# Attention with expert combine: the gathers of a pair of heads issued as two and two

## The edit

The four gathers of a pair stood together behind all splits of the pair. Now those of the pair's first tile stand behind the split of the even head's output weights, ahead of the split of the next even head's query weights, and those of its second tile stand behind the odd head's output split, ahead of the piece of the later layer's weights.

```diff
+                    def fetch(j):
+                        for m in range(PICKS):
+                            pool.indirect_dma_start(
+                                y_pick[m][:, j, :], None, y_dram,
+                                bass.IndirectOffsetOnAxis(slot[:, j, m:m + 1], 0)).then_inc(y_in, 16)
+
                     def split(i, more=True):
                         if not isinstance(i, int) or i > 0:
                             split_q(pool, i, 1)
                         split_o(i, 0)
+                        fetching = isinstance(i, int) and i < FETCH
+                        if fetching:
+                            fetch(2 * i)
                         if more:
                             split_q(pool, i + 1, 0)
                         split_o(i, 1)
+                        if fetching:
+                            fetch(2 * i + 1)
...
                     for i in range(FETCH):
                         split(i)
-                        for j in range(i * NT // FETCH, (i + 1) * NT // FETCH):
-                            for m in range(PICKS):
-                                pool.indirect_dma_start(
-                                    y_pick[m][:, j, :], None, y_dram,
-                                    bass.IndirectOffsetOnAxis(slot[:, j, m:m + 1], 0)).then_inc(y_in, 16)
```

More of the change, by code:

```diff
@@ L1115, in _ @@
                     FETCH = 4
+                    assert NT == 2 * FETCH
                     for u in range(2):
```

## The computation

```python
xn = layernorm(x)
# attention: an index picks 32 keys for each query, then 16 heads of 128
q = (xn @ wq).reshape(B, S, 16, 128); k = xn @ wk; v = xn @ wv
p = softmax(scores of q with the picked keys)
attn = (p @ v_sel).reshape(B, S, 16 * 128) @ wo
# experts: each token goes to its 2 best of 8 experts
out = zeros
for e in range(8):
    y = (silu(x @ w_gate[e]) * (x @ w_up[e])) @ w_down[e]
    out += combine[:, e:e+1] * y
x = x + attn + out
# second layer: a state-space scan and a sparse gated MLP, added to x
```

## Baseline

| | |
|---|---|
| time, median of 3 runs | 775.96 us |
| profiled execution, its own time | 778.15 us |
| its span | 776.5 us |
| granted TensorE clock, mean of the span | 0.966 |
| TensorE (PE) busy | 690.8 us, 89% |
| VectorE (DVE) busy | 594.7 us, 77% |
| ScalarE (ACT) busy | 430.1 us, 55% |
| GpSimd (POOL) busy | 329.5 us, 42% |

### One profiled run, no edit

One profiled execution on the slowest core, in us unless ns is written; L12 is line 12 of the kernel. 1 busy time (PEld: TensorE's weight loads), 2 busy tenths in 40 slices (PEclk: granted clock), 3 DMA queues, 4 the chain that ended last, 5 costly groups with the idle time before them and its releaser, 6 DMA issues. The chain is left out here.

```text
span 776.5 us, 14022 instructions
## 1 busy us (share of the span) xinstructions
PE 690.8 (89%) x3870; PEld 559.8 (72%) x3871; DVE 594.7 (77%) x1441; ACT 430.1 (55%) x962; POOL 329.5 (42%) x496
## 2 busy tenths in 40 slices
PE   3899999699999979999999899999865698888875
PEld 2788888466666657888888688888743487777765
DVE  6379898755555537788889698988752699999997
ACT  2276666422222225555565466666536788888872
POOL 6011164300010115566666455422231267777775
PEclk9999999899999999999999999999976799999999
DMA  7334364011111112222121111110000000000001
GB/s 245 97 122 168 104 225 165 21 41 41 41 54 41 35 55 68 69 81 68 42 61 47 42 41 54 44 41 27 0 1 0 1 1 1 2 1 2 1 1 55
DMA packets 34970, 42.80 MB, mean 55 GB/s; under 512 B 4720, under 2 KB 31152, under 8 KB 33904
## 3 DMA queue, kind: packets, MB, share of 16 engines
q1 hardware_dynamic: 32336, 35.21, 14.3%
q0 software_dynamic: 2592, 7.08, 2.7%
HBM read 33.10 MB, written 9.18 MB: 54 GB/s over the span
## 5 line engine op out<-in xcount | busy, mean ns | idle before, releaser
L1255 ACT ACTIVATE sc<-sc,nmax 128x128 f32<-128x128 f32 (+3 forms) x128 | 71.5, 559 | 47.9 <-DVE nmax L1304 47.8
L807 PE MATMUL ps<-ew,xT 128*128 x184 | 84.4, 602 | 0.7 <-ACT xT L840 0.4
L1881 DVE TENSOR_TENSOR_SCAN hs<-da,ps 128x512 f32<-128x512 f32 x64 | 74.2, 1197 | 0.0
L64 POOL TENSOR_SCALAR wq_h<-wq_raw 128x256 fp32r<-128x256 f32 x48 | 19.7, 410 | 116.4 <-PE ps L59 65.3
L1248 ACT ACTIVATE pT_h<-ps 128x128 fp32r<-128x128 f32 (+3 forms) x128 | 55.0, 430 | 21.2 <-PE ps L1186 18.5
L1304 DVE CUSTOM_DVE_ANT_0 sc<-ps,index 128x128 f32<-128x128 f32 (+3 forms) x128 | 61.7, 485 | 4.5 <-PE ps L59 0.8
L1318 DVE TENSOR_TENSOR pT_l<-ps,pT_h 128x128 fp32r<-128x128 f32 (+3 forms) x128 | 61.8, 485 | 3.5 <-ACT pT_h L1248 1.1
L1313 DVE TENSOR_SCALAR sc<-sc,rrec 128x128 f32<-128x128 f32 (+3 forms) x128 | 61.0, 476 | 4.6
L771 POOL DMA_DIRECT2D y_scratch<-e_y x22 | 12.0, 546 | 123.3 <-DVE e_y L870 123.3
L589 DVE SCALAR_TENSOR_TENSOR index<-irelu,small,index 128x128 f32<-128x128 f32 (+3 forms) x128 | 63.4, 553 | 0.8 <-ACT irelu L565 0.2
L57 PE MATMUL ps<-xnT_h,wq_h 128*128 128x512 f32 x128 | 54.4, 425 | 8.6 <-POOL wq_l L437 3.8
(11 more groups left out here) (243 smaller groups left out, 2188.4 us busy)
## 6 DMA issues: line engine op xcount, KB each, us to landing
ew<-in_L_experts SPq DMA_DIRECT2D x8, 1536.0 KB, 6.8
wq_raw<-in_L_attn_wq SPq DMA_DIRECT2D x32, 128.0 KB, 2.2
wo_raw<-in_L_attn_wo SPq DMA_DIRECT2D x32, 128.0 KB, 2.2
slots_scratch<-zero_row SPq DMA_DIRECT2D x1, 2944.0 KB, 10.7
xg<-slots_scratch SPq DMA_DIRECT2D x23, 128.0 KB, 2.0
y_scratch<-e_y POOLq DMA_DIRECT2D x22, 128.0 KB, 2.0
wq_raw<-in_L_attn_wq_idx SPq DMA_DIRECT2D x16, 128.0 KB, 2.2
xg<-in_L_mlp SPq DMA_DIRECT2D x8, 256.0 KB, 2.8
```

Source lines behind the costliest of these rows:

```text
L807: last = pe.matmul(ps[:, bank, :], xT[:, u, k, :], ewf[:, bass.ds(e * WE + (at + k * HE), HE)], start=k == 0, stop=k == KD - 1)
L1255: act.activation(pr[:, u, j, 0:width(j)], sc[:, u, j, 0:width(j)], ACT.Exp, bias=nmax[:, u, j:j + 1], scale=-1.0, accum_out=rowsum[:, u, j ...
L1881: dve.tensor_tensor_scan(hs[:, p % RH, k, :], da[:, p % RD, k, :], ps[:, DB + k, :], 0.0, ALU.mult, ALU.add).then_inc(s_scan, 1)
```

## Expected

TensorE was taken to set the pace in the four pairs with gathers, except for three waits on GpSimd's query split. Removing them gave 775.96 - 3 x 1.47 = 771.5 us, range 770.8 to 773.6.

## Measured

Change in run time: -0.28%.

The changed kernel takes 774.12 us (median of 22 runs) against 776.37 us of the kernel before, run beside it (22 runs): a ratio of 0.9972, 95% interval 0.9960 to 0.9985. It is faster, by 2.2 us (1.2 to 3.1), half of the 4.4 us forecast.

The account below looks back on a forecast made before the run.

Parts of the forecast that it names:

- The waits end: Odd heads' query projections: the split comes at least 2.23 us sooner, ending three TensorE waits worth 1.47 us each.
- The couple in the even head's idle time is nearly free: Ahead of the even head's query split: two gathers of about 2.23 us fit 2.45 us of GpSimd idle time.
- The stage then goes at 8.0 us a head: Attention's four pairs with gathers: with the waits gone, TensorE sets a pace of 8.0 us per head, giving 771.5 us.
- VectorE as a possible loss: After the odd heads' waits end, VectorE may become the next wait and part of the gain be lost; no size given.
- The way to a slower kernel: Middle gathers share DMA with the weight load; even heads' projections wait 1.5 us per pair: 782 us; slower, chance 0.03.

## Review

### Why the prediction was right in direction and wrong in size

**Measured outcome and main cause.** The kernel got 2.2 us faster (1.2 to 3.1) and not 4.4. The waits that the change aimed at are gone. About half of their worth is lost again, because the gathers now stand ahead of the piece of the later layer's weights: its cast and subtraction on GpSimd start 3.1 us behind the output split instead of 0.16, and fall on VectorE's scalings of the probabilities, which end only behind them and for which TensorE waits. The number that shows it: from the first query projection of attention to the eighteenth the changed kernel takes 136.0 us (mean of three traces) and the kernel before 138.4 us (two traces); with all gathers where the change puts them, but these splits cut to 32 of 512 columns in the four pairs, it is 134.1 us (one trace), 4.3 us less than before. The whole time of that kernel was 0.9945 of the time before (0.9923 to 0.9968), also 4.3 us less, but 1.9 us of its trace were saved in later heads, which this account does not explain.

**The waits end: right.** The prediction said that the odd head's query split comes at least 2.23 us sooner, more than the 1.47 us that it is late. It begins 6.23 us behind the first matmul of the projection before it (324.50 - 318.27) instead of 8.21 us (326.32 - 318.11). That is 1.98 us sooner, less than said but enough, and three waits of 3.8 us in all are gone from every trace of the changed kernel.

**The couple in the even head's idle time is nearly free: right.** The prediction put two gathers of about 2.23 us into 2.45 us of idle time. They take 3.1 us there (326.93 to 330.06 us), more than that, since GpSimd also idles 0.80 us ahead of the first gather. It costs TensorE nothing: the split behind them ends at 331.49 us and its projection starts at 334.56 us.

**The stage then goes at 8.0 us a head: wrong, and the step that failed.** The prediction followed TensorE's needs from GpSimd and left out what GpSimd's moved work does to VectorE; it named VectorE as a possible loss but gave it no price. The 128x512 scaling takes 1.02 to 1.05 us instead of 0.49 in three steps, and TensorE's weight loads wait 0.34, 0.34 and 0.32 us for it. The steps last 8.34 us: 3 x 0.34 = 1.0 us lost. In the first pair two small scalings take 1.50 and 1.55 us, and its two steps last 17.1 us instead of 16.0 and 16.1 in two traces of the kernel before: 1.1 us lost. With the piece's work cut to 32 of 512 columns they last 16.3 us, so about 0.9 us of this is the piece's. The rest was not tested; in both kernels a 128x384 scaling of the first step takes 0.9 us, beside the split of the query weights (0.42 to 0.61 us in the three traces before). Of 3 x 1.47 = 4.4 us this leaves 2.3 us; the traces gave 2.4 us for the stretch from the first projection to the eighteenth, and the medians 2.2 us.

**What the medians leave open.** Over its span the kernel before was granted a TensorE clock of 0.962 to 0.973 in 28 runs on one chip, with times of 771.61 to 781.11 us. At 0.966 to 0.968, where all 12 runs of the changed kernel on that chip lie, ten of its runs have a median of 776.7 us, against 772.9 us of the changed kernel. So the 2.2 us between the medians depend in part on the clocks that were granted, and how large that part is stays open; the account above rests on the stretch from the first projection to the eighteenth, in traces at mean clocks of 0.960 to 0.967.

**How the collision reads in the trace.** In three pairs the long scaling ends 0.30 us behind the end of the cast that it met (322.81 and 323.11; 339.12 and 339.42; 355.43 and 355.73 us): it looks as if held until the cast is through. A subtraction that reads one operand from PSUM, the memory that TensorE writes its results to, in the same stretch beside GpSimd's own subtraction, took 0.68 us, against 0.69 without. Not everything between tiles in SBUF, the on-chip memory of the other tiles, is held: a reciprocal of one column took its usual 0.15 us during the cast (321.90 us). The Trainium skill, GPSIMD Engine Reference, 8. Key points, says that GpSimd shares its SBUF interfaces with VectorE and contends with instructions in a two-port mode or with two SBUF inputs. The Trainium skill, VectorE: DVE Perf Modes, Mode 2×_2P — use both read ports for one tensor, counts single-source operations between SBUF tiles, such as this scaling, among those that can use both read ports. This case's traces agree: 1.02 us for the scaling beside the cast against 0.49 us, and no change for the operation with a PSUM input.

**What moving the piece back does.** With the second couple put behind the piece the three steps were 7.97 to 8.00 us, but in the first pair the cast then met a long scaling, and a step took 10.17 us in its trace; that kernel's ratio of 0.9977 (0.9953 to 1.0001) is not told apart from the change's. Its median of 772.80 us, against 772.91 us of the changed kernel on the same chip, fits such a step in most of its runs. Whether it is typical is open, as there is one trace.

**The way to a slower kernel** that the prediction named, the moved gathers delaying the weight loads and with them the even head's split (782 us), did not happen: TensorE waits for no weight split between 286 and 374 us in any trace of the changed kernel.

### What to carry to other kernels

When work on GpSimd is moved, ask not only who waits for it but also which VectorE instructions it will now run over. Here the scalings from SBUF to SBUF that began during a GpSimd cast or subtraction ended 0.1 to 0.3 us behind it (1.02 us instead of 0.49), while a subtraction with a PSUM input kept its time (0.68 us). A row whose duration doubles without a change of form is the sign. A start-up stretch should be priced from more than one trace: the first pair of the kernel before differed by 1.5 us and more between traces (15.17 us to its third projection, 13.53 and 13.68 us in two others).

### What the hardware showed that was not expected

- In these traces the scaling is held for the rest of GpSimd's instruction, and not slowed by a share: 128x128 and 128x256 scalings, 0.29 and 0.35 us elsewhere, took 1.50 and 1.55 us beside a cast and a subtraction of 1.10 and 1.53 us.
- It goes the other way too: where, with the piece cut short, the 128x512 scaling had begun first (318.13 to 318.62 us), GpSimd's 128x256 split took 0.58 us instead of 0.40.
- TensorE's clock fell in the first pair of some traces. In one trace of the kernel before the granted clock was 0.57 for 3 us, behind a wait of 0.30 us for a scaling; with the second couple put behind the piece it was 0.53 for 3 us, behind a wait of 0.75 us, near the lower of the two levels (1.2 GHz of 2.4), and four turns took 1.11 us instead of 0.66. Another trace of the kernel before had a wait of 0.29 us at the same place and kept 1.00, and so did the later pairs with their waits of 1.24 us. What decides it is open.

The windows of the first pair with the second couple behind the piece (from:to us, length, busy time and instructions of PE, PEld, DVE, ACT and POOL, then the granted clock, DMA share, GB/s):

```profile
290.40:295.90 5.50, 3.24 (x20) 2.42 (x18) 5.23 (x14) 2.90 (x8) 4.76 (x8) 0.95 0.28 81
295.90:298.90 3.00, 3.00 (x11) 2.76 (x12) 2.11 (x10) 1.47 (x5) 2.54 (x3) 0.53 0.36 94
298.90:300.60 1.70, 1.70 (x5) 0.71 (x4) 1.54 (x6) 0.71 (x2) 1.58 (x3) 1.00 0.62 200
```

The clock is low in the second window alone; in the first TensorE was busy for 3.24 of 5.50 us.
